# The four passes with the late low parts moved to the end of the first product behind an evacuation

**Profile.** One profiled execution on the slowest core, in us unless ns is written; L12 is line 12 of the kernel. 1 busy time (PEld: TensorE's weight loads), 2 busy tenths in 40 slices (PEclk: granted clock), 3 DMA queues, 4 the chain that ended last, 5 costly groups with the idle time before them and its releaser, 6 DMA issues.

```text
span 1199.4 us, 18844 instructions
## 1 busy us (share of the span) xinstructions
PE 1137.9 (95%) x7262; PEld 785.5 (65%) x7263; DVE 639.3 (53%) x1144; ACT 532.8 (44%) x905; POOL 46.8 (4%) x14
## 2 busy tenths in 40 slices
PE   4999899999988999999999999999699999999987
PEld 4885677875678878987898789888333333333332
DVE  4307872138948887888788878877411111111111
ACT  4213672215767755774577457843221212212111
POOL 2210001300030000000000000000000000000000
PEclk9999999999999999999999999999699999999989
DMA  8000021000036334623562356247305509969995
GB/s 308 19 1 1 2 97 46 1 1 1 2 142 250 111 141 176 254 105 140 201 230 103 153 197 237 87 178 293 160 0 211 208 29 360 422 241 400 421 422 240
DMA packets 28667, 197.54 MB, mean 165 GB/s; under 512 B 3664, under 2 KB 4176, under 8 KB 4944
## 3 DMA queue, kind: packets, MB, share of 16 engines
q1 hardware_dynamic: 28624, 196.95, 42.5%
HBM read 196.42 MB, written 0.52 MB: 164 GB/s over the span
## 4 chain that ended last, share of the span: by engine, by line
PE 81%; DVE 8%; ACT 4%; DMA 3%; issue 3%; SPq 0%; DVEq 0%; ACTq 0%
PE bank L79 15%; PE bank L81 14%; PE bank L80 14%; PE bank L1685 14%; PE bank L1713 7%; PE bank L585 6%; PE bank L610 3%; DMA raw<-w_stream 3%; PE bank L1220 2%; PE bank L633 2%; DVE s_own L516 2%; DVE raw L516 1%; PE bank L1245 1%; PE bank L1647 1%; ACT w_hi L88 1%
## 5 line engine op out<-in xcount | busy, mean ns | idle before, releaser
L97 DVE TENSOR_TENSOR w_lo<-raw,w_hi 128x2048 fp32r<-128x2048 f32 x63 | 144.8, 2307 | 21.4 <-ACT w_hi L88 21.1
L88 ACT ACTIVATE w_hi<-raw 128x2048 fp32r<-128x2048 f32 x67 | 127.6, 1920 | 31.2 <-DMA raw<-w_stream 16.4
L1685 PE MATMUL bank<-piece,xg 128*64 128x512 f32 x520 | 141.1, 595 | 0.0
L79 PE MATMUL bank<-hT_hi,w_hi 128*128 128x256 f32 x384 | 109.4, 285 | 2.9 <-DVE hT_lo L994 2.9
L81 PE MATMUL bank<-hT_hi,w_lo 128*128 128x256 f32 x384 | 108.7, 283 | 0.0
L80 PE MATMUL bank<-hT_lo,w_hi 128*128 128x256 f32 x384 | 108.7, 283 | 0.0
L1685 PE MATMUL bank<-raw,xg 128*64 128x512 f32 x312 | 99.2, 632 | 5.9 <-DMA raw<-w_stream 5.4
L1713 PE MATMUL bank<-piece,hidden_T 128*64 128x512 f32 x416 | 94.4, 595 | 0.8 <-ACT hidden_T L1506 0.8
L1618 DVE TENSOR_TENSOR y_lo<-bank,y_hi 128x512 fp32r<-128x512 f32 x13 | 9.0, 692 | 154.3 <-ACT y_hi L1518 154.3
L542 DVE COPY v_all<-bank 128x512 f32<-128x512 f32 x32 | 22.1, 692 | 124.9 <-PE bank L81 124.9
L1609 DVE TENSOR_TENSOR hidden<-bank,silu 128x512 f32<-128x512 f32 x26 | 18.0, 692 | 119.2 <-PE bank L1685 119.2
(11 more groups left out here) (259 smaller groups left out, 2396.2 us busy)
## 6 DMA issues: line engine op xcount, KB each, us to landing
raw<-w_stream SPq DMA_DIRECT2D x96, 1024.0 KB, 4.8
piece<-w_stream SPq DMA_DIRECT2D x72, 1024.0 KB, 12.3
raw<-ctx_t SPq DMA_DIRECT2D x8, 1024.0 KB, 7.1
rows<-layer_rows SPq DMA_DIRECT2D x4, 1280.0 KB, 6.6
raw<-w_cross SPq DMA_DIRECT2D x4, 1024.0 KB, 6.2
v_all<-mask SPq DMA_DIRECT2D x1, 1024.0 KB, 6.9
x_res<-x SPq DMA_DIRECT2D x1, 512.0 KB, 3.5
out<-x_res SPq DMA_DIRECT2D x1, 512.0 KB, 2.8
```

The lines of the kernel that those rows point to most:

```text
L79: pe.matmul(out, w_hi, m_hi, start=first, stop=False)
L88: act.activation(dst[:].rearrange("p k n -> p (k n)"), m.raw[:, s % RING, :], ACT.Copy).then_inc(m.hi_done[s % RING], 1)
L97: eng.tensor_tensor(l_[:].rearrange("p k n -> p (k n)"), m.raw[:, s % RING, :], h[:].rearrange("p k n -> p (k n)").bitcast(F32), ALU.subtr ...
L1685: last = pe.matmul(m.bank[group][strip(s), :], xg_rows(k), m.piece[2 * group + s][:, k, :], start=k == 0, stop=k == KT - 1, tile_position= ...
```

**Starting point.**

| | us |
|---|---|
| time before, median of 3 | 1201.32 (1200.41 to 1201.94) |
| time of the profiled execution | 1201.28, span 1199.4 |
| TensorE matmul busy | 1137.9 (95%) |
| VectorE, ScalarE, GpSimd busy | 639.3, 532.8, 46.8 |
| chain that ended last | PE 81%, DVE 8%, ACT 4%, DMA 3%, issue 3% |
| mean granted TensorE clock | 0.985 |
| step from one 128x512 matmul's start to the next, at 189 us | 0.43 |
| the same at 193 us | 0.23 |

**Computes.**

```python
x = x + xattn(layernorm(x), ctx, ctx, mask, Wq, bq, Wk, bk, Wv, bv, Wo, bo)
x = x + attn(layernorm(x), W_qkv, W_r, W_o, u, v, ln1, W_ff1, b_ff1, W_ff2, b_ff2, ln2)   # 4 layers
x = x + experts(layernorm(x), gate_kernel, w0, w1, wo)                                    # top 2 of 8
# xattn: q = x @ Wq.T + bq, k = ctx @ Wk.T + bk, v = ctx @ Wv.T + bv
#        out = softmax(where(mask, q @ k.T / sqrt(32))) @ v @ Wo.T + bo
# attn:  q, k, val = split(h @ W_qkv); kr = r @ W_r
#        vec = softmax(((q + u) @ k.T + (q + v) @ kr.T) / 8) @ val
#        h = layernorm(h + vec @ W_o); h = layernorm(relu(h @ W_ff1 + b_ff1) @ W_ff2 + b_ff2)
```

**Change tried.** A new helper, `low_parts_last`, makes one product in two halves: for each of the four blocks first the two passes that don't read the late low part, then, behind a wait for that low part, the four passes that do. The product now starts when the high part is there. It is used for the first product of the queries (f = 0), the first key product of each context chunk, both Wo products, the first query product of each layer and the first feed-forward products by token of each batch. The number of passes and their operands are the same.

```diff
@@ -79,6 +79,23 @@
     pe.matmul(out, w_hi, m_hi, start=first, stop=False)
     pe.matmul(out, w_hi, m_lo, start=False, stop=False)
     return pe.matmul(out, w_lo, m_hi, start=False, stop=last)
+
+
+def low_parts_last(pe, out, w_hi, w_lo, m_hi, m_lo, low_moves, low_ready):
+
+    for k in range(KT):
+        pe.matmul(out, w_hi(k), m_hi(k), start=k == 0, stop=False)
+        if low_moves:
+            pe.matmul(out, w_lo(k), m_hi(k), start=False, stop=False)
+        else:
+            pe.matmul(out, w_hi(k), m_lo(k), start=False, stop=False)
+    low_ready()
+    for k in range(KT):
+        if low_moves:
+            last = pe.matmul(out, w_hi(k), m_lo(k), start=False, stop=k == KT - 1)
+        else:
+            last = pe.matmul(out, w_lo(k), m_hi(k), start=False, stop=k == KT - 1)
+    return last
 
 
 def split_hi(act, m, s, iteration=0, per=0, hi=None):
@@ -593,11 +610,16 @@
         pe_transpose4(pe, m, m.bank[b], [m.xn[:, b, k * P:(k + 1) * P] for k in range(KT)], m.ident[:]).then_inc(
             m.xnT_mm, 1)
     wait_unit(pe, m.lo_done, S_WQ)
-    pe.wait_ge(m.xT_lo_done, B)
+    pe.wait_ge(m.xT_hi_done, B)
     for f in range(KT):
+        out, cols = m.bank[2 + f // 2][:, (f % 2) * B * P:(f % 2 + 1) * B * P], slice(f * P, (f + 1) * P)
+        if f == 0:
+            last = low_parts_last(pe, out, lambda k: m.c_hi[1][:, k, 0:P], lambda k: m.c_lo[1][:, k, 0:P],
+                                  lambda k: m.xT_hi[:, k, :], lambda k: m.xT_lo[:, k, :], True,
+                                  lambda: pe.wait_ge(m.xT_lo_done, B))
+            continue
         for k in range(KT):
-            last = three_passes(pe, m.bank[2 + f // 2][:, (f % 2) * B * P:(f % 2 + 1) * B * P],
-                                m.c_hi[1][:, k, f * P:(f + 1) * P], m.c_lo[1][:, k, f * P:(f + 1) * P],
+            last = three_passes(pe, out, m.c_hi[1][:, k, cols], m.c_lo[1][:, k, cols],
                                 m.xT_hi[:, k, :], m.xT_lo[:, k, :], k == 0, k == KT - 1)
         if f % 2:
             last.then_inc(m.q_mm, 1)
@@ -638,10 +660,15 @@
     for b in range(B):
         def keys(n):
             c_hi, c_lo = ctx_slot(m, n)
-            wait_unit(pe, m.lo_done, S_CTX + n)
+            wait_unit(pe, m.hi_done, S_CTX + n)
             for f in range(KT):
                 if n % NCH:
                     pe.wait_ge(m.k_done, (n - 1) * KT + f + 1)
+                if f == 0:
+                    low_parts_last(pe, m.bank[0][:], lambda k: m.w_hi[1][:, k, 0:P], lambda k: m.w_lo[1][:, k, 0:P],
+                                   lambda k: c_hi[:, k, :], lambda k: c_lo[:, k, :], True,
+                                   lambda: wait_unit(pe, m.lo_done, S_CTX + n)).then_inc(m.k_mm, 1)
+                    continue
                 for k in range(KT):
                     last = three_passes(pe, m.bank[f][:], m.w_hi[1][:, k, f * P:(f + 1) * P],
                                         m.w_lo[1][:, k, f * P:(f + 1) * P], c_hi[:, k, :], c_lo[:, k, :],
@@ -706,12 +733,11 @@
     wait_unit(pe, m.lo_done, S_WO)
     slot = S_WO % RING
     for b in range(B):
-        pe.wait_ge(m.vec_lo, (b + 1) * KT)
-        for k in range(KT):
-            last = three_passes(pe, m.bank[2 + b][:], m.vecT_hi[:, k, b * P:(b + 1) * P],
-                                m.vecT_lo[:, k, b * P:(b + 1) * P], m.w_hi[slot][:, k, :], m.w_lo[slot][:, k, :],
-                                k == 0, k == KT - 1)
-        last.then_inc(m.o_mm, 1)
+        rows = slice(b * P, (b + 1) * P)
+        pe.wait_ge(m.vec_hi, (b + 1) * KT)
+        low_parts_last(pe, m.bank[2 + b][:], lambda k: m.vecT_hi[:, k, rows], lambda k: m.vecT_lo[:, k, rows],
+                       lambda k: m.w_hi[slot][:, k, :], lambda k: m.w_lo[slot][:, k, :], False,
+                       lambda: pe.wait_ge(m.vec_lo, (b + 1) * KT)).then_inc(m.o_mm, 1)
 
 
 
@@ -1174,7 +1200,7 @@
             pe.wait_ge(m.kr_tok_done, i * 2 + u + 1)
             pe_transpose4(pe, m, m.bank[KR_BANKS[u]], [m.ff_t[:, u, t * P:(t + 1) * P] for t in range(4)],
                           m.ident[:]).then_inc(m.krT_mm, 1)
-        pe.wait_ge(m.hT_lo_done, (i + 1) * B)
+        pe.wait_ge(m.hT_hi_done, (i + 1) * B)
 
         def by_feature(unit0, banks, sem, free):
 
@@ -1184,6 +1210,11 @@
                 free(o)
                 for q in range(2):
                     cols = slice((2 * (o % 2) + q) * P, (2 * (o % 2) + q + 1) * P)
+                    if unit0 == U_WQ and o == 0 and q == 0:
+                        low_parts_last(pe, m.bank[banks[0]][:, 0:B * P], lambda k: w_hi[:, k, 0:P],
+                                       lambda k: w_lo[:, k, 0:P], lambda k: m.hT_hi[:, k, :], lambda k: m.hT_lo[:, k, :],
+                                       True, lambda: pe.wait_ge(m.hT_lo_done, (i + 1) * B))
+                        continue
                     for k in range(KT):
                         last = three_passes(pe, m.bank[banks[o]][:, q * B * P:(q + 1) * B * P], w_hi[:, k, cols],
                                             w_lo[:, k, cols], m.hT_hi[:, k, :], m.hT_lo[:, k, :],
@@ -1292,6 +1323,13 @@
         def hidden_by_token(n):
             u, b = FF1_TOK_ORDER[n]
             w_hi, w_lo = unit(U_FF1 + u)
+            if u == 0:
+                rows = slice(b * P, (b + 1) * P)
+                pe.wait_ge(m.h1T_hi, i * B + b + 1)
+                low_parts_last(pe, m.bank[FF1_TOK_BANKS[n]][:], lambda k: m.hT_hi[:, k, rows],
+                               lambda k: m.hT_lo[:, k, rows], lambda k: w_hi[:, k, :], lambda k: w_lo[:, k, :], False,
+                               lambda: pe.wait_ge(m.h1T_lo, i * B + b + 1)).then_inc(m.ff1_tok_mm, 1)
+                return
             for k in range(KT):
                 if n == 1 and k == 2:
                     normed_by_feature(1)
@@ -1320,10 +1358,8 @@
             last.then_inc(m.ff1_mm, 1)
 
 
-        pe.wait_ge(m.h1T_lo, i * B + 1)
         hidden_by_token(0)
         hidden_by_token(1)
-        pe.wait_ge(m.h1T_lo, i * B + 2)
         hidden_by_token(2)
         hidden_by_token(3)
         hidden_by_feature(4)
```

**Outcome.** The edit saved 0.97% of the run time.

| | before | after |
|---|---|---|
| time, median of 4 runs | 1201.63 us | 1189.90 us (1188.17 to 1191.69) |
| ratio, 95% interval | | 0.9903 (0.9891 to 0.9915) |
| profiled execution: time, span | 1201.28, 1199.4 | 1188.17, 1186.1 |
| mean granted TensorE clock | 0.985 | 0.990 |

The account below looks back on a forecast made before the run. TensorE, busy for 95% of the span and carrying 81% of the chain, was taken as the bound. Queries 0.9, keys 3.3, Wo with layer 0 1.2 and layers 3.0 sum to 8.4 us: 1193.0 us, 8 times in 10 between 1190.5 and 1197.5.

Parts of the forecast that it names:

- Queries of the cross attention: TensorE's 4.8 us wait for xT_lo before the queries: high parts ready 0.98 us before the start, so 0.9 us goes.
- Keys of the second batch: 2.69 us wait before these keys: eight early passes at 0.43 us each leave the path, 3.4 us, counted as 3.3.
- Wo and the start of layer 0: 2.79 us wait before Wo shrinks to about 1.5, becoming a wait for GpSimd; with layer 0's hT wait, 1.2 us gained.
- layer 0's hT wait: Wait of 1.2 us in layer 0, counted with an earlier norm of x as a gain of 1.2 us.
- Layers: Three other hT_lo waits, 1.7 us together, and four of 0.45 us before the feed-forward product go almost whole: 3.0 us.
- Experts: The experts, with their loads, start earlier by the same amount as the summed gain; no term of their own.

**Why the prediction was wrong.**

The main cause of the gain is as forecast: TensorE, busy for 95% of the span, no longer stands idle while VectorE makes the low parts. With the same order of passes but the waits left ahead of the first pass the kernel took 1202.37 us against 1200.79 us before, so the order itself gives nothing. The forecast was 1193.0 us (1190.5 to 1197.5), a gain of 8.4 us; measured were 1189.9 us, 11.7 us less. The way the gain comes about was right, and its size was not: the layers were put at 3.0 us and gave 4.7, and the experts were put at no change and took 1.8 and 2.0 us less in two profiles of the changed kernel. Wo with the start of layer 0 gave 0.2 to 1.6 us more than its 1.2. Gains of a part are read below from one product's first pass to another's, in profiles of the kernel before and of the changed ones.

**Queries of the cross attention: 0.9 us forecast.** The wait did shrink from 4.8 to 4.0 us, and the first pass came 0.5 and 0.8 us earlier. At the first key product 0.64 and 0.01 us of that was left in two profiles of the changed kernel. But the one profile of the kernel before is the earliest of its sort here: in six profiles with the old wait the first key product starts at 25.52 (that one) to 26.66 us, 26.04 in the mean, and in three with the new wait at 24.88 to 25.51, 25.28 in the mean, 0.76 us earlier. So the term is near its forecast as far as that scatter lets one see; it was not timed alone. The scatter goes with the clock: the 128x256 passes step by 0.21 us at first (256 columns, so 1.2 GHz) and by 0.12 us later, and over the nine profiles the last slow step starts anywhere from 19.3 to 22.5 us.

**Keys of the second batch: 3.3 us forecast, 3.3 us measured.** Changed alone, this product gave 2.23 us by its earlier start and 1.07 us behind it, because the clock stayed at 2.4 GHz; the kernel took 1197.67 us, 3.1 us less. In the kernel before the idle of 2.69 us was followed by steps of 0.43 us. The profiles of all five kernels that keep this wait show such a stretch, some 3.4 us at a granted clock of 0.50, and none of the four profiles with a wait of 0.45 us does.

**Wo and the start of layer 0: 1.2 us forecast, 1.4 to 2.8 us measured.** The forecast was that Wo's earlier end turns into a longer wait for GpSimd's subtraction, perhaps with a slow clock behind it, and that only an earlier norm and layer 0's hT wait remain. That happened: the wait before layer 0 grew from 1.06 to 3.27 us. It grew by more than Wo's earlier start, since behind the shorter wait Wo's own passes kept the upper clock level and the last sum into x began 5.76 us behind Wo's first pass instead of 7.22. What the longer wait costs is not fixed. In one profile of the changed kernel the first product of layer 0 stepped by 0.23 us behind it, in another the same product began like this (timeline of the second profile):

```profile
359.51 0.80 PE L79 MATMUL bank<-w_hi,r_hi 128*128 128x512 f32 x1 [3.27 <-POOL w_lo L114]
360.10 0.63 PE L80 MATMUL bank<-w_lo,r_hi 128*128 128x512 f32 x1
...
362.24 0.56 PE L79 MATMUL bank<-w_hi,r_hi 128*128 128x512 f32 x1
362.63 0.40 PE L80 MATMUL bank<-w_lo,r_hi 128*128 128x512 f32 x1
```

There the passes went at 0.43 us a step until 362.24, and from Wo's first pass to layer 0's queries only 0.23 us were gained, against 1.60 us in the first profile; Wo's own first pass came 1.2 us earlier in both. With Wo changed alone the clock fell too (granted 0.50 for the next 5.8 us), and the kernel took 1201.85 us, 1.1 us more than before. With ten extra matmuls in the wait it did not fall, and the kernel took 1200.22 us, 1.5 us less. So the slow clock is what took this gain back. The Trainium skill, TensorE: Matmul & The Clock Gate, section "What's actually happening", says that the chip judges TensorE's activity in a window that runs freely and isn't tied to the start of the kernel, so that a change of clock falls in different places from run to run. The two profiles of one kernel, at the upper level and at the lower behind the same 3.27 us, agree with that. In the whole change the Wo part still paid by the medians: without it the kernel took 1191.93 us against 1189.76, each uncertain by some 1.6 us.

**Layers: 3.0 us forecast, 4.7 us measured.** This step failed by its size. The forecast added up the idle that the profile shows at the matmul rows, three waits of 0.56 us before the query products and four of 0.45 us before the first feed-forward products, 3.5 us, and took off 0.5 us without a reason. Each of these waits was worth 0.17 us more than its idle. Behind layer 0's queries the changed layers took 4.70 and 4.84 us less in two profiles, and 4.57 us less with the layers changed alone; unchanged layers differed by at most 0.07 us where nothing was moved in them. The next rows are the queries of layer 1, of the kernel before and then of the changed one.

```profile
489.65 1.07 PE L585 MATMUL bank<-ident,ff_t 128*128 128x128 f32 x8
...
491.28 0.39 PE L79 MATMUL bank<-hT_hi,w_hi 128*128 128x256 f32 x1 [0.56 <-DVE hT_lo L994]
```

```profile
482.24 1.07 PE L602 MATMUL bank<-ident,ff_t 128*128 128x128 f32 x8
...
483.15 0.38 PE L87 MATMUL bank<-hT_hi,w_hi 128*128 128x256 f32 x1
```

Before, the product starts 491.28 - 489.65 = 1.63 us behind the start of the transposes, after 0.91 us. That is 0.72 us, not 0.56: a matmul that needn't wait starts 0.16 us before the record of the one ahead of it ends (483.15 against 482.24 + 1.07 = 483.31), and the idle is counted only from that end. In the same way a wait shorter than the overlap isn't seen at the matmul at all. The feed-forward product of the second batch had one, which in the kernel before shows at the weight load only:

```profile
560.27 0.40 PE L81 MATMUL bank<-ff_hi,hT_lo 128*128 128x512 f32 x1
...
560.68 0.19 PEld L79 LDWEIGHTS bank<-w_hi,hT_hi 128*128 128x128 f32 x1 [0.45 <-DVE hT_lo L1099]
560.69 0.50 PE L79 MATMUL bank<-w_hi,hT_hi 128*128 128x512 f32 x1
```

From 560.27 to 560.69 is 0.42 us, where an undisturbed step is 0.23. Counted from start to start, a layer gains 0.73 us at the queries and 0.62 us at the first feed-forward product (a step of 0.85 us became 0.23). The second batch's feed-forward product gains some 0.2 us more, and the first step behind each of the two waits 0.1 us; in return 0.37 us are given back at the transposes between the products, which now wait for the second norm, so that these about cancel. Three layers with the first and four with the second are 3 x 0.73 + 4 x 0.62 = 4.7 us.

**Experts: no change forecast, 1.8 and 2.0 us less in two profiles.** Nothing in them was changed. The forecast had them start earlier and last as long. In the profile before TensorE left the lower clock about 5.5 us after their first big product began, in that after at most 2.6 us after it (rows of the granted clock by stretch, before and then after; us, busy time of PE, PEld, DVE, ACT and POOL with their counts, clock, DMA share, GB/s):

```profile
858.00:861.00 3.00, 3.00 (x8) 0.85 (x10) 2.33 (x9) 1.28 (x1) 0.00 (x0) 0.50 0.00 0
861.00:864.00 3.00, 3.00 (x10) 0.85 (x8) 0.00 (x0) 0.00 (x0) 0.00 (x0) 0.60 0.03 5
```

```profile
846.00:849.00 3.00, 2.61 (x8) 0.81 (x10) 2.78 (x11) 1.62 (x2) 0.00 (x0) 0.52 0.00 0
849.00:852.00 3.00, 3.00 (x18) 0.98 (x16) 0.02 (x1) 0.60 (x1) 0.00 (x0) 1.00 0.00 0
```

That product starts at 857.85 and at 846.39, so the lower level lasts into the sixth microsecond before and ends within the third after. Over nine profiles with the same experts the stage took from 356.85 to 360.98 us. The three shortest are the two of the changed kernel (356.85 and 357.02) and one with the keys changed alone (357.31); the mean granted clock of the stage is 0.97 in these three and 0.96 in the other six. So a gain of this size also came without most of the change, and it goes with where the clock falls and rises. Whether the changed kernel meets it at a better moment as a rule, or was lucky in two profiles, stays open; without the experts the two profiles gained 11.5 and 9.6 us, the timing 11.7 us with an interval of about 10.2 to 13.1.

The keys, the layers and Wo timed alone add up to 6.2 us (3.1, 4.2 and -1.1), less than the whole even with 0.8 us for the queries, although the stages in which these parts lie add up. The difference lies in stretches where the clock decides, and in medians that are uncertain by 1 to 1.6 us each; it was not taken apart further.

**What to carry to other kernels.**

When an operand comes in two parts of which one is late, start the product on the part that is there: where TensorE bounds the kernel, each wait that goes is worth its idle, plus the overlap that the wait had broken (0.17 us here), plus the slow clock behind it where there is one (here behind the waits of 2.69 and 2.79 us, and in two profiles of three behind the 3.3 us before layer 0). Price such a wait from the start of one matmul to the start of the next, and look at the weight loads' waits too, since idle at a matmul is counted only from the modelled end of the one before. Before giving an engine an earlier end, look at what it waits for next: a longer single wait can lose more by the clock than the earlier end is worth, and a few matmuls without use in it can hold the clock.

**What was not expected of the hardware.**

The clock's level behind a wait isn't set by the length of that wait alone: behind the same 3.27 us it was 2.4 GHz in one profile of the changed kernel and 1.2 GHz in another. The 2.77 to 2.80 us before Wo, in contrast, were followed by some 3.4 us at a granted clock of 0.50 in all five kernels that keep this wait, and the 1.63 us in the other four profiles were not. And the clock can fall late: with only the layers changed, Wo's first passes behind a wait of 2.80 us stepped by 0.23 us, and then by 0.43 us from 357.38 to 360.37:

```profile
356.34 0.47 PE L79 MATMUL bank<-w_hi,vecT_hi 128*128 128x512 f32 x1 [2.80 <-DVE vecT_lo L590]
...
356.88 0.39 PE L81 MATMUL bank<-w_hi,vecT_lo 128*128 128x512 f32 x1
357.11 0.47 PE L79 MATMUL bank<-w_hi,vecT_hi 128*128 128x512 f32 x1
357.38 0.63 PE L80 MATMUL bank<-w_lo,vecT_hi 128*128 128x512 f32 x1
```
